# Attention over 16 heads, stepped by four heads and two key tiles, with row sums over pairs of key tiles

## The diff under test

A step is now four heads at two key tiles, in two phases of four scores, with the max tiles between the scores. The context of the step before stands between the two phases. Off the diagonal GpSimd adds the exponentials of the step's two key tiles, and the ones matmul runs once on the sum, two steps later; on the diagonal it runs per key tile as before. probs has four buffers of four heads. The end of a block works on the banks themselves: a transposition of bank 7 in blocks of 32, the reciprocal of one column of each block, a transposition of it broadcast back, and a product with bank 6. The keys lie in seven slots of 512 instead of two groups of 2048, the row maxima are stored and loaded by SyncE in place of GpSimd, the transposition of the maxima comes four tiles into the next block's, and w_out0 and its gate are loaded at the end of the stage, since their buffers are in use until then. The mixing buffers move into tokens_b. Lines removed and small parts are left out of the diff ("...").

```diff
...
+            KS = 7
+            PS = 4
+            kst = sb(ctx, "kst", [P, KS, 4, 512], F32R)
             qst = sb(ctx, "qst", [P, QS, 4, 512], F32R)
...
+            probs = sb(ctx, "probs", [P, PS, 4, 512])
+            pairs_own = sb(ctx, "pairs_own", [P, 4, 512])
+            pairs = [early_square, pairs_own]
             ones = sb(ctx, "ones", [P, HD])
...
+            turned_rec = sb(ctx, "turned_rec", [P, TB * 4])
             FW = 64
...
+            fw = [tokens_b[:, 6144 + 1024 * i:7168 + 1024 * i].rearrange("p (c d) -> p c d", c=H0 // P)
+                  for i in range(2)]
...
+            def tiles_of(n):
+                return 4 * TB * (n % NB + 1)
+
+            TURN_AFTER = 4
+            slots = []
+            for n in range(NQ):
+                for i in range(tiles_of(n)):
+                    if n and i == TURN_AFTER:
+                        slots.append((n - 1, tiles_of(n - 1)))
+                    slots.append((n, i))
+            slots.append((NQ - 1, tiles_of(NQ - 1)))
...
+            turn_at = [slot_at[(n, tiles_of(n))] for n in range(NQ)]
+
+            LEAD = 5
+            AFTER_LOAD = 4
+            PRELUDE = turn_at[0] + 7
...
+                done, per_quad = PRELUDE, []
+                goals = [(quads_before(n) - LEAD, turn_at[n] + 1) for n in range(1, NQ)]
+                for q in range(QUADS):
+                    free = max(n for n in range(NQ) if n < QS or quads_before(n - QS + 1) + AFTER_LOAD <= q)
+                    limit = slot_at[(free + 1, 0)] if free + 1 < NQ else len(slots)
+                    need = [-(-(goal - done) // max(by - q, 1)) for by, goal in goals if goal > done]
+                    now = min(max([0] + need), limit - done)
+                    per_quad.append(range(done, done + now))
+                    done += now
+                return per_quad
+
+            max_of_quad = schedule()
+            quad_of_turn = [next((q for q in range(QUADS) if turn_at[n] in max_of_quad[q]), -1) for n in range(NQ)]
+
+            steps = [(n, i) for n in range(NQ) for i in range(2 * (n % NB + 1))]
+
+            def off_diagonal(s):
+                n, i = steps[s]
+                return i < 2 * (n % NB)
+
+            def off_index(s):
+                n, i = steps[s]
+                return off_before(n) + i
...
                         if n >= QS:
...
+                            sp.wait_ge(score_mm, 4 * quads_before(n - QS + 1))
                         for part, (qs, ks) in enumerate(((q_hi, k_hi), (q_hi, k_lo), (q_lo, k_hi))):
                             rows = slice(HD * part, HD * part + HD)
                             sp.dma_start(qst[rows, n % QS, :, :].bitcast(F32),
                                          qs[g, :, cols].rearrange("(h d) t -> d h t", h=4)).then_inc(q_loaded[n % QS], 16)
...
+                            sp.dma_start(kst[rows, n % KS, :, :].bitcast(F32),
+                                         ks[g, :, cols].rearrange("(h d) t -> d h t", h=4)).then_inc(k_loaded[n % KS], 16)
+
+                    def rows_of_max(n):
+                        sp.wait_ge(rows_ready, n + 1)
+                        if n >= QS:
+                            sp.wait_ge(score_mm, 4 * quads_before(n - QS + 1))
+                        sp.dma_start(max_dram[n % 2], max_rows[:, n % 2, :].bitcast(F32)).then_inc(rows_stored, 16)
+                        sp.wait_ge(rows_stored, 16 * (n + 1))
+                        sp.dma_start(qst[BIASROW:BIASROW + 2, n % QS, :, :].bitcast(F32),
+                                     max_dram[n % 2].rearrange("(part h t) q -> part h (t q)", part=2, h=4)
+                                     ).then_inc(max_stored[n % QS], 16)
+
+                    for n in range(QS):
+                        load(n)
+                    loads = [(quads_before(n - QS + 1), 1, n) for n in range(QS, NQ)]
+                    turns = [(quad_of_turn[n], 0, n) for n in range(NQ)]
+                    for _, is_load, n in sorted(loads + turns):
+                        (load if is_load else rows_of_max)(n)
+                    sp.wait_ge(pairs_used, off_before(NQ))
+                    sp.wait_ge(ctx_done, NQ - 1)
+                    load_early_projection(sp, a["w_out0"], 0)
 
...
+                    def add_pair(s):
+                        o = off_index(s)
+                        if o >= 2:
+                            pool.wait_ge(pairs_used, o - 1)
+                        for h in range(4):
+                            pool.wait_ge(exp_done, 4 * (2 * s + 1) + h + 1)
+                            nc.gpsimd.tensor_tensor(pairs[o % 2][:, h, :], probs[:, 2 * s % PS, h, :],
+                                                    probs[:, (2 * s + 1) % PS, h, :], ALU.add).then_inc(pair_ready, 1)
...
+                    for i in range(KS):
+                        pool.wait_ge(ones_ready, i + 1)
...
+                    def phase(s, half):
+                        tiles = max_of_quad[2 * s + half]
+                        for h in range(4):
+                            score(s, half, h)
+                            for slot in tiles[len(tiles) * h // 4:len(tiles) * (h + 1) // 4]:
+                                max_step(slot)
+
+                    def sum_pair(s):
+                        n, i = steps[s]
+                        o = off_index(s)
+                        pe.wait_ge(pair_ready, 4 * (o + 1))
+                        for h in range(4):
+                            mm = nc.tensor.matmul(bank[7][HD * h:HD * h + HD, :], ones[:], pairs[o % 2][:, h, :],
+                                                  start=(i == 0), stop=False)
+                        mm.then_inc(pairs_used, 1)
+
+                    def context(s):
+                        n, i = steps[s]
                         g, j = divmod(n, NB)
...
+                        diagonal = not off_diagonal(s)
+                        last = i == 2 * j + 1
                         if i == 0 and n:
...
+                            pe.wait_ge(ctx_done, n)
+                        for half in range(2):
+                            q, kt = 2 * s + half, 2 * i + half
+                            c0 = first_column(n, kt)
+                            pe.wait_ge(exp_done, 4 * q + 4)
+                            for h in range(4):
+                                at = HD * (4 * g + h)
+                                mm = nc.tensor.matmul(bank[6][HD * h:HD * h + HD, c0:512], v[:, kt, at:at + HD],
+                                                      probs[:, q % PS, h, c0:512], start=(kt == 0),
+                                                      stop=(last and half == 1))
+                            if not diagonal:
+                                mm.then_inc(probs_read, 1)
+                        if not diagonal:
+                            return
+                        for half in range(2):
+                            q, kt = 2 * s + half, 2 * i + half
+                            c0 = first_column(n, kt)
+                            for h in range(4):
+                                mm = nc.tensor.matmul(bank[7][HD * h:HD * h + HD, c0:512], ones[:],
+                                                      probs[:, q % PS, h, c0:512], start=(kt == 0),
+                                                      stop=(last and half == 1))
+                            mm.then_inc(probs_read, 1)
 
                     for slot in range(PRELUDE):
...
+                        max_step(slot)
+                    for s, (n, i) in enumerate(steps):
+                        phase(s, 0)
+                        if s >= 2 and off_diagonal(s - 2):
+                            sum_pair(s - 2)
+                        if s:
+                            context(s - 1)
+                        phase(s, 1)
+                    context(len(steps) - 1)
 
...
+                    for s, (n, i) in enumerate(steps):
+                        for half in range(2):
+                            q = 2 * s + half
+                            c0 = P * max(2 * i + half - TB * (n % NB), 0)
+                            for h in range(4):
+                                sh = 4 * q + h
                                 act.wait_ge(score_mm, sh + 1)
...
+                                if q >= PS and h == 0:
+                                    act.wait_ge(probs_read, q - PS + 1)
+                                if q >= PS and off_diagonal(s - 2):
+                                    act.wait_ge(pair_ready, 4 * off_index(s - 2) + h + 1)
+                                nc.scalar.activation(probs[:, q % PS, h, c0:512], bank[3 + sh % 3][:, c0:512],
                                                      ACT.Exp, scale=SCALE).then_inc(exp_done, 1)
...
 
...
+                        dve.wait_ge(max_mm, slot + 1)
+                        if i == tiles_of(n):
                             if n >= 2:
                                 dve.wait_ge(max_stored[(n - 2) % QS], 16 * ((n - 2) // QS + 1))
...
```

(108 more changed lines are left out.)

141 lines of the change are left out of this document (29 added, 112 removed).

## The computation

```
qkv = x @ W_qkv + b_qkv                       # S = 2048, 16 heads of 32
scores = einsum('bhqd,bhkd->bhqk', q, k) / sqrt(32)
scores = where(causal, scores, -10000)
probs = softmax(scores, axis=-1)
ctx = einsum('bhqk,bhkd->bhqd', probs, v)
out = ctx @ W_out + b_out
```

## Baseline

| | us |
|---|---|
| median of three runs | 2217.8 |
| lowest, highest | 2215.11, 2218.77 |
| span of the profiled execution | 2218.1 |
| PE busy in the span | 2069.1 (93%) |
| DVE, ACT, POOL busy | 1155.8, 654.2, 216.8 |

### One profiled run, no edit

How to read it: one execution, slowest core, us unless ns; L and a number is a source line. 1 busy time by engine, 2 the same in 40 slices (tenths; PEclk the granted TensorE clock), 3 DMA queues, 4 the chain that set the end, 5 groups by cost and what they waited for, 6 DMA issues and landing times. The chain is left out here.

```text
span 2218.1 us, 26207 instructions
## 1 busy us (share of the span) xinstructions
PE 2069.1 (93%) x10472; PEld 1399.2 (63%) x10472; DVE 1155.8 (52%) x1988; ACT 654.2 (29%) x1184; POOL 216.8 (10%) x226
## 2 busy tenths in 40 slices
PE   6997899999999999786999999999899878999998
PEld 4685444444444443365888888888688457888886
DVE  4543687676576675275434444433542584344434
ACT  3321244444444445533111111111322232111111
POOL 1124023322400000030000000000000300000000
PEclk9997799999999999898999999999999999999999
DMA  8626322232231010112000000000200002000002
GB/s 301 205 100 164 75 49 59 59 77 59 51 66 31 8 24 1 53 47 91 28 2 29 29 29 29 1 1 1 84 10 1 29 0 67 29 29 10 15 1 76
DMA packets 61915, 111.91 MB, mean 50 GB/s; under 512 B 6449, under 2 KB 21441, under 8 KB 61761
## 3 DMA queue, kind: packets, MB, share of 16 engines
q1 hardware_dynamic: 53312, 84.52, 13.5%
q0 software_dynamic: 8480, 25.71, 4.0%
HBM read 84.77 MB, written 25.44 MB: 50 GB/s over the span
## 5 line engine op out<-in xcount | busy, mean ns | idle before, releaser
L813 DVE TENSOR_REDUCE part_max<-banks 128x1 f32<-128x512 f32 (+2 forms) x640 | 376.5, 619 | 178.2 <-PE banks L692 115.5
L779 ACT ACTIVATE probs<-banks 128x512 f32<-128x512 f32 (+3 forms) x640 | 307.3, 531 | 402.9 <-PE banks L717 201.7
L737 PE MATMUL banks<-probs,tokens_a 128*32 128x512 f32 (+3 forms) x1280 | 300.3, 548 | 5.4 <-ACT sum_copy L768 5.3
L742 PE MATMUL banks<-probs,ones 128*32 128x512 f32 (+3 forms) x1280 | 300.3, 548 | 0.0
L692 PE MATMUL banks<-kst,qst 96*128 96x512 f32 (+2 forms) x640 | 273.0, 456 | 17.0 <-DMA kst<-k_hi 13.5
L692 PEld LDWEIGHTS banks<-kst,qst 96*128 96x128 f32 x640 | 124.9, 202 | 216.6 <-DVE part_max L813 171.5
L717 PE MATMUL banks<-qst,kst 98*128 98x512 f32 (+2 forms) x640 | 214.9, 408 | 10.4 <-DMA qst<-max_dram 10.4
L1248 DVE TENSOR_TENSOR tokens_a<-banks,tokens_a 128x512 f32<-128x512 f32 x224 | 151.5, 688 | 73.6 <-PE banks L216 71.9
L1273 DVE TENSOR_TENSOR tokens_b<-banks,tokens_b 128x512 f32<-128x512 f32 x64 | 44.3, 691 | 265.8 <-ACT tokens_b L1194 265.8
L214 PE MATMUL banks<-h_hi,f_wg_hi 128*128 128x512 f32 x432 | 170.0, 394 | 12.3 <-DVE f_wg_lo L1212 12.3
L214 PE MATMUL banks<-f_d_hi,f_hid_hi 128*128 128x512 f32 x432 | 171.7, 397 | 5.9 <-issue 3.6
(11 more groups left out here) (182 smaller groups left out, 3244.3 us busy)
## 6 DMA issues: line engine op xcount, KB each, us to landing
tokens_a<-in_L_wmod SPq DMA_DIRECT2D x12, 1024.0 KB, 6.8
qst<-q_hi SPq DMA_DIRECT2D x32, 256.0 KB, 5.8
kst<-k_hi SPq DMA_DIRECT2D x32, 256.0 KB, 8.5
tokens_b<-in_L_attn_x SPq DMA_DIRECT2D x4, 1024.0 KB, 13.1
q_hi<-qk_out_hi POOLq DMA_DIRECT2D x16, 256.0 KB, 3.4
q_lo<-qk_out_lo POOLq DMA_DIRECT2D x16, 256.0 KB, 3.4
k_hi<-qk_out_hi POOLq DMA_DIRECT2D x16, 256.0 KB, 3.1
k_lo<-qk_out_lo POOLq DMA_DIRECT2D x16, 256.0 KB, 3.1
```

Of the source, the lines that this page charges most:

```text
L737: nc.tensor.matmul(bank[6][HD * h:HD * h + HD, c0:512], v[:, kt, HD * (4 * g + h):HD * (4 * g + h) + HD], probs[:, sp_ % 3, u, c0:512], st ...
L742: mm = nc.tensor.matmul(bank[7][HD * h:HD * h + HD, c0:512], ones[:], probs[:, sp_ % 3, u, c0:512], start=first, stop=last)
L779: nc.scalar.activation(probs[:, sp_ % 3, u, c0:512], bank[3 + sh % 3][:, c0:512], ACT.Exp, scale=SCALE).then_inc(exp_done, 1)
L813: nc.vector.tensor_reduce(part_max[:, n % 2, ht, c:c + 1], bank[slot % 3][:, 0:wide], AX_X, ALU.max).then_inc(max_read, 1)
```

## Forecast, written ahead of the run

The prediction took TensorE, busy 98 to 99 us of every 100, to set the attention's pace. About 52 us saved and 10 us added gave 2217.8 - 52 + 10 = 2176 us, range 2158 to 2200.

## Measured

Run time went down by 2.6%.

The changed kernel takes 2160.07 us, median of four runs (2158.9 to 2161.04), beside 2218.28 us of the kernel before: a ratio of 0.9739, 95% interval 0.9725 to 0.9754. That is 58 us less; 42 were forecast.

What follows compares the result with a forecast made beforehand.

Steps and rivals of the forecast that it cites:

- The row sums of pairs: Off the diagonal in the attention, adding key tiles in twos halves 88 us of row sums: 44 us less on TensorE.
- The waits for ScalarE's copies: ScalarE's copies of the row sums, for which TensorE waited 5.3 us, go.
- the transposition of the maxima: Moved four tiles back, it no longer idles TensorE; no separate size given.
- GpSimd's additions are off the path: 192 added tiles at 1.28 us, 5.1 us a step against over 6 us of TensorE, plus one step of slack: no cost.
- I take 10 us: Total cost allowed for longer score phases, the next block's first context waiting for the finish, and late output projection weights.
- what the prediction feared: Eight scores in a row between two contexts: VectorE's 0.69 us a max tile and ScalarE's exponentials leave TensorE little room.
- the prediction expected 0.3 to 0.4 us more a step: In the last block, without max tiles, eight scores in a row cost 0.3 to 0.4 us more a step.
- The other two fears: The next block's first context waits for the whole finish; output projection weights load only at the stage's end; within 10 us.
- a VectorE with more room than it had: In the attention, VectorE taken as busy 52 to 62 us of every 100, TensorE 98 to 99.
- its slower case: Starved three-bank rings: 0.8 us in each of 80 steps, 1 us each finish, 80 us less 52: 2246 us; chance 0.07.

## Review

### Why the prediction held, and which steps of it missed

The time, 2160 us, lay inside the range forecast, 2158 to 2200, near its low end, and on the side forecast. The sum behind it had one term right, one missing and one far too small, and the last two cancelled. That the number came out close is luck.

In what follows a wave is four matmul parts side by side, each on 32 columns of TensorE, as the context and the row sums use them; scores and max tiles (which VectorE reduces to row maxima) are matmuls on 128 columns. The excess of a matmul is its time to the next start beyond the shortest that its shape has anywhere.

The main cause, which the prediction did not have: TensorE goes from 128-column matmuls to a group of waves and back 80 times instead of 320, and each time costs it 0.3 to 0.4 us. The excess at these edges shrank from 130 to 33 us; a part of the 97 us, up to 15, has only moved to other places. With the groups cut up again, 112 more of them and the same matmuls, it rose from 33 to 73 us. With the row sums put back on TensorE for every key tile, and the rest of the change kept, the kernel took 2187.6 us, 32 us less than before; so more than half of the gain does not need the pair sums.

The row sums of pairs were forecast at 44 us: right in size. The waves of TensorE fell by 41 us. The waits for ScalarE's copies, 5.3 us, went as forecast; the transposition of the maxima, which was to idle TensorE no longer, still did so once, for 2.7 us in place of 6.1.

"GpSimd's additions are off the path" was wrong in part. Their own time is, since TensorE waited for them 2.1 us in all. But they hold up small casts, copies and subtractions of VectorE in SBUF, which take 0.17 us by themselves and up to 1.33 us beside an addition, and four times TensorE stood for 2 to 3 us behind them. With these operations written as reductions, and the additions left as they were, the kernel took 2143.0 us, 17 us less. So the pair sums were worth some 27 us in the changed kernel, not the 41 that TensorE saved.

"I take 10 us" for the longer phases, the finish and the late weights was too small; this is the term that was mis-sized. The excess between scores and max tiles rose from 43 to 104 us. Of these 62 us some 12 stand at the lower clock, some 15 belong to matmuls behind a small mask matmul, which are slow in both kernels and of which more stand between scores now, and 35 are left. These fit what the prediction feared, eight scores and their max tiles in a row without waves in which VectorE and ScalarE catch up with the three banks of each. With VectorE's reductions cut to 256 columns the kernel took 2121.3 us, 39 us less, and 19 of the 35 us went; with ScalarE's exponentials cut off the diagonal, 2151.6 us, 8 us less. In the last block the prediction expected 0.3 to 0.4 us more a step; eight scores there take 3.57 us where four groups of two took 2.64, 0.9 us more in spite of three edges less. What the other 16 of the 35 us are was not taken apart further. The other two fears came to nothing: TensorE waited 0.6 us for VectorE's work at the end of a block, and 7.9 us for the output projection's weights, less than the 11.5 us of before.

The prediction also starts from a VectorE with more room than it had: busy 52 to 62 us of 100, from two windows, one of which has no max tiles after 863 us. From 300 to 500 us VectorE was at 75 to 76 before the change (busy us of TensorE's matmuls, its weight loads, VectorE, ScalarE and GpSimd, in this order):

```profile
300.00:400.00 100.00, 96.42 (x602) 41.47 (x601) 75.73 (x139) 45.85 (x90) 38.84 (x34) 1.00 0.29 64
```

The two misses, 97 us gained and some 80 lost, mostly come from the same change of grouping. With the row sums back on TensorE, and all else as in the changed kernel, the excess at the edges is 31 us and that between scores and max tiles 103: 99 us gained and 60 lost there. The loss is about the 80 us that the prediction gave to its slower case (starved banks in the longer phases); an estimate from these figures without the gain at the edges, 41 us of waves less 80, comes out slower than before. Cutting the groups into pieces moved 40 us one way and about as much the other, and left the time at 2160.5 us.

The clock took a part. From the first score to the last wave, the time weighted with what the granted clock lacked of full speed is 17 us before and 37 after. Some 7 us of it arise at the start, where TensorE stays at 1.2 GHz until about 267 us instead of 253. Twelve more max tiles ahead of the first score brought the rise forward to about 260 us, and the kernel took 2155.8 us, 4 us less; what exactly keeps the clock low there stays open.

### What to carry to other kernels

Count how often TensorE changes between full-width matmuls and groups of four side by side on 32 columns each, and price the edge from the starts of neighbouring matmuls, not from busy time, which showed 98% full with 130 us of edges inside. A larger group is not free: here four times the length saved 97 us of edges and lost 60 to 80 us between them, and groups of an intermediate length took the same time. So weigh the edges saved against VectorE's and ScalarE's time per bank (0.68 and 0.60 us here, against 0.23 us for the matmul) in the stretch between groups. And before GpSimd gets work in SBUF, look for VectorE's small copies and two-input operations in SBUF on a chain that TensorE waits for, and write them as reductions or move them.

### What was not expected of the hardware

Going from 128-column matmuls to waves of four 32-column ones and back costs 0.33 us by the rows of one group, and 0.41 us by the excess over all groups, with the lower clock and what a mask matmul ahead of a group adds: 130.0 us over 318 groups before, 32.6 over 79 after. A single 32-column matmul between two scores cost 0.12 us with its own time: 0.23 us from the score ahead, 0.03 to the next, and 0.32 instead of 0.23 for that one. A 512-column matmul with 128 columns of weights takes 0.23 us from start to start in a dense row, but 0.30 to 0.35 right behind a small mask matmul, in 256 of 273 cases at the full clock in the changed kernel, the others longer. A VectorE cast of 128x16 took up to 1.24 us beside a GpSimd addition of 1.28 us, a reduction of the same data 0.17 us with the same additions running.
